# Order of GpSimd's norm offsets, residual additions and one masked score in a recurrent layer with a gated feed-forward

**Profiler page.** How to read it: one execution, slowest core, us unless ns; L and a number is a source line. 1 busy time by engine, 2 the same in 40 slices (tenths; PEclk the granted TensorE clock), 3 DMA queues, 4 the chain that set the end, 5 groups by cost and what they waited for, 6 DMA issues and landing times.

```text
span 544.8 us, 8803 instructions; the slowest of 8 cores (537.9 to 544.8 us)
## 1 busy us (share of the span) xinstructions
PE 509.8 (94%) x2722; PEld 241.4 (44%) x2722; DVE 359.5 (66%) x683; ACT 188.1 (35%) x296; POOL 120.0 (22%) x189
## 2 busy tenths in 40 slices
PE   4799989999999999965799999999999999999996
PEld 2455534445554444422355444444444444444442
DVE  4768656666777789864256566666666668966444
ACT  2523444554443311133621344333333343121111
POOL 2636312222327000422241531111121100000000
PEclk9899999999999999998799999999999999999999
DMA  8999999998999330554729797444444520032342
GB/s 239 186 107 157 161 165 145 138 150 133 148 168 197 88 117 21 163 184 117 202 70 213 146 219 138 78 79 77 78 78 78 79 39 1 1 134 80 117 135 77
DMA packets 37452, 66.77 MB, mean 123 GB/s; under 512 B 3295, under 2 KB 12639, under 8 KB 37408
## 3 DMA queue, kind: packets, MB, share of 16 engines
q0 software_dynamic: 18672, 36.19, 44.8%
q1 hardware_dynamic: 15504, 28.32, 16.4%
q10 hardware_dynamic: 3232, 1.72, 1.2%
HBM read 89.28 MB, written 8.39 MB: 179 GB/s over the span
## 4 chain that ended last, share of the span: by engine, by line
PE 76%; DMA 7%; DVE 5%; issue 5%; POOL 3%; ACT 2%; SPq 1%; ACTq 0%; DVEq 0%; POOLq 0%
PE bank L476 49%; PE bank L532 20%; DMA xr<-xpfm 3%; DMA xs<-xtm 2%; DMA out<-xr 1%; DVE bst L862 1%; DMA hT<-gu 1%; DVE bst L863 1%; PE bank L657 1%; PE bank L468 1%; ACT xnt_all L1144 1%; PE bank L544 1%; ACT sg_all L1130 1%; PE bank L620 1%; PE bank L638 1%
## 5 line engine op out<-in xcount | busy, mean ns | idle before, releaser
L476 PE MATMUL bank<-xs,S_w 128*128 128x512 f16 x552 | 140.7, 381 | 2.2 <-ACT bank L1185 2.2
L476 PE MATMUL bank<-xnT,gu 128*128 128x512 f16 x368 | 95.4, 382 | 0.9 <-DVE sg_all L839 0.9
L476 PEld LDWEIGHTS bank<-xs,S_w 128*128 128x128 f16 x552 | 52.2, 98 | 63.3 <-issue 3.5
L1226 POOL DMA_DIRECT2D gu<-wgu x48 | 26.2, 546 | 202.0 <-PE bank L476 176.6
L1059 DVE TENSOR_TENSOR bank<-bank,m 128x512 f32<-128x512 f32 x46 | 32.2, 699 | 51.9 <-PE bank L476 51.9
L476 PEld LDWEIGHTS bank<-xnT,gu 128*128 128x128 f16 x368 | 34.8, 98 | 41.8 <-issue 2.5
L744 DVE SCALAR_TENSOR_TENSOR hT<-bank,sg_all 128x512 f16<-128x512 f32 x69 | 47.1, 689 | 7.2 <-PE bank L476 6.1
L1067 DVE TENSOR_TENSOR m<-bank,m 128x512 f32<-128x512 f32 x46 | 31.8, 690 | 26.1 <-PE bank L476 25.6
L476 PE MATMUL bank<-xs,gu 128*128 128x512 f16 x184 | 47.3, 380 | 0.0
L476 PE MATMUL bank<-xnT,S_w 128*128 128x512 f16 x184 | 47.2, 379 | 0.0
L839 DVE TENSOR_TENSOR sg_all<-sg_all,bank 128x512 f32<-128x512 f32 x32 | 21.9, 686 | 35.8 <-ACT sg_all L1130 35.8
(11 more groups left out here) (158 smaller groups left out, 726.7 us busy)
## 6 DMA issues: line engine op xcount, KB each, us to landing
gu<-wgu POOLq DMA_DIRECT2D x96, 256.0 KB, 6.8
xr<-xtm SPq DMA_DIRECT2D x16, 512.0 KB, 4.6
out<-xr SPq DMA_DIRECT2D x32, 256.0 KB, 2.3
xs<-xtm SPq DMA_DIRECT2D x12, 512.0 KB, 4.3
wd<-wdt POOLq DMA_DIRECT2D x24, 256.0 KB, 10.5
xr<-xpfm POOLq DMA_DIRECT2D x8, 512.0 KB, 11.8
hT<-gu SPq DMA_DIRECT2D x5, 512.0 KB, 6.3
wd<-xtm SPq DMA_DIRECT2D x4, 512.0 KB, 17.0
```

What stands on the lines that cost most here:

```text
L476: mm = pe.matmul(out=out[:], lhsT=weight(d), rhs=moving(d), start=(start and d == 0), stop=(d == 3), skip_group_check=True)
L1226: g.dma_start(out=gu[idx % NGU][:, 0:1024], in_=wgu[idx % NHC][:, 0:1024]).then_inc(ld_gate[idx % NGU], 16)
```

**Old kernel.**

| what | before |
|---|---|
| time, median of 3 runs | 546.82 us (546.69 to 547.29) |
| the profiled execution | 546.37 us; slowest core's span 544.8 us (cores 537.9 to 544.8) |
| TensorE matmul busy | 509.8 us, 94% of the span |
| VectorE, ScalarE, GpSimd busy | 359.5, 188.1, 120.0 us |
| chain that ended last | 76% TensorE, 7% DMA, 5% VectorE, 5% issue, 3% GpSimd, 2% ScalarE |
| busy in 225 to 235 us | TensorE 8.10, VectorE 9.21, ScalarE 1.84 us; granted clock 1.00 |
| busy in 235 to 245 us | TensorE 5.62, VectorE 5.14, ScalarE 3.27 us; granted clock 0.91 |
| busy in 245 to 255 us | TensorE 5.29, VectorE 3.18, ScalarE 4.51 us; granted clock 0.75 |
| busy in 255 to 265 us | TensorE 5.76, VectorE 4.78, ScalarE 5.21 us; granted clock 0.77 |
| busy in 190 to 225 us | TensorE 35.00 of 35.00 us |
| busy in 265 to 310 us | TensorE 44.71 of 45.00 us |
| first-half and second-half norm passes (L1144) | 16 of about 1.24 us each on ScalarE |
| residual addition on GpSimd (L1301) | 16, mean 1344 ns |

**Task.**

```python
def layer(x, Wq, Wk, Wv, Wo, bo, Wg, bg, decay, w_gate, w_up, w_down):   # x: 4 x 4096 x 1024 f32
    xn = (x - mean(x)) / sqrt(var(x) + 1e-5)                 # over the 1024 features
    q, k, v = xn @ Wq, xn @ Wk, xn @ Wv                       # 64 wide
    g = sigmoid(xn @ Wg + bg)
    # scan over the tokens, S is 64 x 64:
    #   S = decay * S + outer(k_t * g_t, v_t * g_t);  o_t = q_t @ S
    s = o @ Wo + bo
    gate = xn @ (w_gate / 127).T                              # 3072 wide, int32 weights
    up   = xn @ (w_up / 127).T
    y = (silu(gate) * up) @ (w_down / 127).T                  # back to 1024
    return x + s * silu(y)
```

**Change tried.** GpSimd makes the offset `nb` of a tile straight after its root, in the entry `stats`; its entry `norm` is then empty, while ScalarE's stays where it was. In the products m = 3 and m = 4 of every block, the residual addition and its store (`tail`) now stand ahead of the hooks of that product instead of behind them; for m = 2 and m = 7 they stay behind. The hook `score`, `mask` of chunk 7 moves from product 7 of the first half's down stage to product 6, behind `recur` 6.

```diff
         elif m == 3:
-            out += [("wo", (P, 2)), ("dsilu", (P, 2)), ("dfin", (P, 2))] + sums(3)
-            behind = tail(2)
+            out += [("wo", (P, 2)), ("dsilu", (P, 2)), ("dfin", (P, 2))] + sums(3) + tail(2)
         else:
             out += [("tcopy_act", 0)] if P == 0 else []
-            out += [("dsilu", (P, 3)), ("dfin", (P, 3))] + sums(4)
-            behind = tail(3)
+            out += [("dsilu", (P, 3)), ("dfin", (P, 3))] + sums(4) + tail(3)
...
     hooks = {0: [("recur", 4)], 1: [("score", 5), ("mask", 5)], 3: [("recur", 5)], 4: [("score", 6), ("mask", 6)],
-             6: [("recur", 6)], 7: [("score", 7), ("mask", 7)], 8: [("recur", 7)]}
+             6: [("recur", 6), ("score", 7), ("mask", 7)], 8: [("recur", 7)]}
...
                     g.wait_ge(dve_ve, i + 1)
                     g.tensor_tensor(out=rs[:, i:i + 1], in0=ve[:, i:i + 1], in1=mhalf[:],
                                     op=OP.pow).then_inc(pool_rs, 1)
-                elif stage == "norm":
                     g.wait_ge(pool_rs, i + 1)
                     g.tensor_scalar(out=nb[:, i:i + 1], in0=mv[:, 2 * i:2 * i + 1], scalar1=rs[:, i:i + 1],
                                     scalar2=-1.0, op0=OP.mult, op1=OP.mult).then_inc(pool_nb, 1)
```

**Outcome.** The edit saved 2.4% of the run time.

The changed kernel takes 533.64 us (median of 4 runs, 532.71 to 533.95) against 546.76 us for the kernel before in the same comparison (545.2 to 547.29): a ratio of 0.9762, with a 95% interval of 0.9739 to 0.9785. Its profiled execution took 533.95 us; the slowest core's span is 532.4 us, the others' 524.3 to 530.4 us. Executions in which some cores ran at a lower clock than in the others, and which took 22 to 47 us longer, are left out of all ratios and intervals, but not out of the medians.

A forecast was written before the change was run, and what follows sets the result against it. TensorE bounds the kernel except between 227 and 263 us, where transposes wait for norm passes. Transpose waits (14.2 us, 1.5 us left), mask and clock (3.5 us), less 1 us given back, sum to about -17 us: 530.8 us, range 528.0 to 536.0 us.

The forecast's parts named there:

- 1 us is given back: Norm passes of the first half's down stage: VectorE nearly full and ScalarE close too, so 1 us of gain is lost.
- its residual addition at 286.00 us now goes ahead of four weight loads, which helps: Later chain on GpSimd: the addition, now ahead of four weight loads, was said to help; no size given.
- move along: Later chain through stores, copies and GpSimd's weight loads: hangs on the products, so shifts with them; no size given.
- The earlier mask saves most of a 1.0 us wait: First half's down stage: the earlier mask removes most of the recurrence's 1.0 us wait.
- Later transposes waiting little: Down stage, after tile 10's norm, done near 240 us: transposes wait little; 1.5 us of 14.2 us left in all.
- nearly full: VectorE has 22.3 us of work in 40 us, nearly full once they shrink to 24 us; 1 us given back.
- The clock no longer falls: Down stage: twelve products take about 2.6 us, not 4.73 us; with slow transposes and six slow products some 3.5 us saved.
- The rival of the forecast: GpSimd held by a late residual tile, weight loads start second-half windows late: 549 us; chance of slower 0.03.

The follow-up runs named there:

- the first addition put back: The changed kernel with the residual addition and store of output (0,3) alone back behind the statistics of tile 8: 532.16 us, ratio 0.9728.

**Why the prediction was right, and where its terms were not.**

**The main cause.** GpSimd's program order held the norm offsets back, and moving them behind their roots is the whole gain. With that edit alone the kernel took 531.18 us beside 548.76 us, a ratio of 0.9672 (0.9622 to 0.9722), where the full change has 0.9762 (0.9739 to 0.9785). On the slowest core TensorE's transposes of the second half's tiles waited 14.2 us for ScalarE's norm passes, and these 21.7 us for offsets; after the change it is 2.7 us and 5.7 us. Call the stretch from the first copy on ScalarE's queue to the transpose of tile 15 the norm stretch: it took 50.3 us in the mean of the eight cores before, 34.4 us with the change, and 33.0 us with the offset alone.

**The sum.** It was forecast that the transposes' waits of 14.2 us go but for 1.5 us, that most of the mask's wait of 1.0 us goes, that the clock's fall goes with some 3.5 us, and that 1 us is given back: 530.8 us, 528.0 to 536.0 us. Measured were 533.64 us, inside the range and 2.8 us above the forecast. The net 16 us all lie in the norm stretch, which gained 15.9 us; what was missed lies behind it, where 3.2 us were lost and 0.7 us came back. That 16 and 15.9 agree is partly luck: the waits for transposes fell by 10.9 us in the mean (13.6 to 2.7 us) and not by 12.7 us, and the matmuls at a higher clock made up for some of it.

**The step that failed: "its residual addition at 286.00 us now goes ahead of four weight loads, which helps".** It hurts. Before, the four loads were issued ahead of that addition (283.79 to 286.00 us), while GpSimd had nothing else to do: the product it adds was ready at 285.8 us, so the addition lost only some 0.2 us to them. In the changed kernel the loads go out behind it, from 269.97 us, 2.4 us after the start of that output's multiplication on VectorE (267.61 us), where before they went out 1.4 us ahead of it (283.79 against 285.14 us). They are then still in flight beside the last three copies into `hT`, which before were issued when the loads had landed (at 294.8 us), and the last copy took 10.76 us to land instead of 6.42 us. TensorE waits 1.3 to 3.4 us for the copies by core, where it waited 0 to 1.1 us. With this one addition put back behind the loads, that wait fell to 0 to 0.9 us and the ratio to 0.9692 (0.9653 to 0.9730). The stretch from tile 15's transpose to the second half, said to "move along", grew from 34.3 to 37.5 us.

This wait has a second part, which the wait alone does not show. On the five cores that waited 2.8 to 3.4 us the granted clock behind it is 0.83 over ten microseconds, and the two groups of six matmuls took 4.2 to 4.4 us together; on the three that waited 1.3 to 2.0 us it stays at 1.00 and they took 2.9 us. What this costs, some 1.4 us, comes back at once: on the five slower cores TensorE no longer waits the 1.5 us for a multiplication on VectorE that it waits for on the other three at the start of the second half.

**"The earlier mask saves most of a 1.0 us wait."** The wait went, but hardly the time: with offset and mask together, without the additions, the transpose of tile 10 waited 1.8 us on all cores, where with the offset alone it waited 0.7 us behind a mask wait of 1.0 us. VectorE's and ScalarE's lists set that tile's norm pass, and a TensorE that comes sooner only waits longer for it. The term was worth 0.5 us at most (a norm stretch of 32.5 against 33.0 us).

**"Later transposes waiting little."** Right for tiles 11 to 15; tile 10 waits 2.4 us. Some 0.6 us of this are the change's own: the addition of output (0,3) now runs beside VectorE's sums for the next block, which take 2.09 us instead of 1.02 us, and with that addition alone put back the wait was 1.8 us. The forecast had VectorE "nearly full" and still saw no price in what GpSimd does beside it.

**"The clock no longer falls."** It still falls on half of the cores, and yet the term was not too large. On cores 2, 5, 6 and 7 the granted clock is 0.83 to 0.85 in the ten microseconds around the 2.4 us wait, and their norm stretch is 35.2 us long; on the other four, with the same wait, it stays at 1.00 and the stretch takes 33.5 us. An estimate from these rows: without TensorE's waits the stretch took 35.7 us in the mean before, and takes 30.8 us on four cores and 32.5 us on the others. So the clock gave back some 4.9 and 3.2 us, 4.0 us in the mean, for the 3.5 us forecast.

**The rival of the forecast**, that GpSimd would be held by a late residual tile and the weights with it, did not happen: at 268.44 us the addition starts 0.14 us after its product. But it looked at the right place: it was the order of addition and weight loads that cost time, by the copies and not by the weights.

**What to carry to other kernels.**

When engines walk one list in order, look for short instructions that another engine waits for and that sit behind unrelated waits: here 0.27 us offsets, the one of tile 10 made 9.5 us after its root was ready, cost 17.3 us of the norm stretch. Move only those, and price each further reordering by itself: of three parts of this change the offsets gave all, the mask 0.5 us at most, and the additions cost 3.9 us. Before a transfer is moved behind a piece of work, look at what its new neighbours on the DMA engines are, and at whether the piece of work had been waiting for it at all.

**What the runs showed of the hardware.**

**VectorE and GpSimd hold each other up.** Groups of VectorE's sums `S_w<-hT,kvp` by form, in the changed kernel beside GpSimd's addition (line, engine, operation, tiles, shapes, count, busy us, mean ns, idle before):

```profile
L1298 POOL TENSOR_TENSOR xr<-sg_all,xr 128x512 f32<-128x512 f32 x1 | 1.6, 1581 | 2.7 <-DVE sg_all L837 2.7
L767 DVE TENSOR_TENSOR S_w<-hT,kvp 128x512 f16<-128x512 f16 x1 | 1.5, 1490 | 0.0
...
L767 DVE TENSOR_TENSOR S_w<-hT,kvp 128x1024 f16<-128x1024 f16 x1 | 0.7, 683 | 0.0
```

and with the offset and the mask alone, where no addition runs beside them:

```profile
L769 DVE TENSOR_TENSOR S_w<-hT,kvp 128x1024 f16<-128x1024 f16 x1 | 0.7, 684 | 0.0
...
L769 DVE TENSOR_TENSOR S_w<-hT,kvp 128x512 f16<-128x512 f16 x1 | 0.4, 419 | 0.0
```

The first sum, under way when the addition starts, keeps its 0.68 us; the addition takes 1.58 us, where its usual time is 1.27 us; and the second sum, which meets an addition under way, takes 1.49 us for 0.42 us and ends 0.29 us after the addition. The Trainium skill, in "SBUF — State Buffer", section "Who interferes with whom", states that a VectorE instruction with two SBUF inputs contends with a GpSimd instruction that reads SBUF. The same section states that issue order decides which of the two blocks. The trace agrees here: the one that came first ran at its own speed, and the other was longer by 1.07 us for an overlap of 1.21 us, or by 0.31 us for one of 0.46 us. The statistics, which read one tensor, kept 0.68 us beside the addition. One thing stays open: in the runs with the offset alone and with the offset and the mask, six such second sums began 0.4 to 0.7 us ahead of the addition by the record, just as GpSimd was issuing weight loads, and still took 2.0 to 2.3 us. Sums beside weight loads alone took 0.68 to 0.70 us, no longer than without them. So the recorded start does not always tell which of the two comes first.

**The granted clock can part the cores of one execution.** With the same wait of 2.4 us ahead of tile 10 on all eight cores, four fell toward the lower level, 1.2 GHz (0.83 to 0.85 over ten microseconds), and four stayed at 2.4 GHz (1.00). Six matmuls behind it took 2.27 us on a fallen core, against 1.46 us on a core of the run with the first addition put back. Behind the later wait for the copies the clock fell on all five cores that waited 2.8 to 3.4 us, and on none of the three that waited 1.3 to 2.0 us. Why only four fell at the first, the runs don't say.

**A transfer's issue can be long too.** In the changed kernel SyncE's issue of the second of three copies into `hT` lasted 5.06 us, with four weight loads, two residual loads and the first copy not yet landed; the same issue took 0.65 us in the kernel before, when the weight loads had landed. That the full DMA engines are the reason was not tested.
